# Keys and values shared by all heads, and the pass for the row maximum as pairs of 64-row matmuls

### What does this kernel compute?

```python
def attn(z, wq, wk, wv, fcq_w, fcq_b, fck_w, fck_b, fcv_w, fcv_b, fco_w, fco_b):
    q = z @ wq @ fcq_w + fcq_b
    k = z @ wk @ fck_w + fck_b
    v = z @ wv @ fcv_w + fcv_b
    # split q, k, v into 16 heads of 64
    scores = jnp.einsum('bihd,bjhd->bhij', q, k) / jnp.sqrt(64.0)
    out = jnp.einsum('bhij,bjhd->bihd', jax.nn.softmax(scores, axis=-1), v)
    return out.reshape(b, n, 1024) @ fco_w + fco_b

x = x + 0.5 * ffn(layernorm(x))
x = x + attn(layernorm(x))
x = x + 0.5 * ffn(layernorm(x))
```

### What was edited?

The key projection of each head is multiplied into the query weights (a 64 x 64 matrix for each head, made once), so that all heads of a sequence use the same 64-wide keys `u[1]`, `keys_h` and `keys_up`; the value projection is multiplied into the output weights, so that they share the same values `vv[b]`. These products are made by `attn_weights`, on TensorE in float32, between the blocks of the first feed-forward layer; each of its 14 pieces goes through one bank that ScalarE and VectorE empty. The fills `k` and `v` are gone; the values of the 2 sequences are made ahead of the heads. The maximum pass has 8 tiles of 128 x 1024: each is a pair of 64-row matmuls, one on rows 0 to 63 and one on rows 64 to 127, into two banks, and one reduction over both. The 129-column matmul of the values becomes one of 65 and one of 64 columns into the same columns of PSUM, which the addition `add_acc` on GpSimd did before. The row of maxima reaches `q2` by a DMA, not by VectorE.

```diff
...
-        FILLS = [('q', 0), ('k', 0), ('q', 1), ('m', 0), ('k', 1), ('m', 1), ('m', 2), ('m', 3), ('m', 4), ('m', 5), ('m', 6), ('m', 7), ('m', 8), ('m', 9), ('m', 10), ('m', 11), ('m', 12), ('m', 13), ('m', 14), ('m', 15), ('r', 0), ('v', 0)]
-        PE_FILLS = [([], [0]), ([1, 2], []), ([], []), ([3, 4], [5, 6]), ([7], []), ([8], []), ([9, 10], []), ([], [11]), ([12], [13]), ([14], [15]), ([16], [17]), ([], [18]), ([], [19]), ([], []), ([], [20, 21]), ([], [])]
-        ACT_FILLS = [[0], [1, 2, 3], [4], [], [], [], [5, 6], [], [], [7, 8, 9], [], [10, 11, 12, 13, 14, 15, 16, 17, 18], [], [19, 20], [21], []]
-        DVE_FILLS = [[0, 1, 2], [3, 4], [5, 6], [], [7, 8], [9, 10], [], [11, 12, 13, 14, 15], [16, 17, 18, 19], [], [], [], [20, 21], [], [], []]
+        FILLS = [('q', 0)] + [('m', n) for n in range(JB)] + [('r', 0)]
+        PE_FILLS = [([], [0]), ([], []), ([1], []), ([], [2]), ([3], []), ([], []), ([4], []), ([5], []), ([6], []), ([], []), ([7], []), ([8], []), ([], []), ([9], []), ([], []), ([], [])]
+        ACT_FILLS = [[0], [], [], [], [], [], [], [], [], [], [], [], [], [9], [], []]
+        DVE_FILLS = [[], [0], [1], [2], [3], [], [4], [5], [6], [], [7], [8], [], [], [], []]
 
         PV_AT = [[-7], [-6, -5], [-4], [-3, -2, -1], [], [0], [], [], [1], [2, 3], [4], [], [5], [6], [], [7, 8]]
-        ACC_STEP, ADD_STEP, NORM_STEP = (4, 5, 13)
+        ACC_STEP, NORM_STEP = (4, 9)
         DVE_SPLITS = (10, 13, 15)
 
 
...
+            def max_row(h):
+
+                sp.wait_ge(maxrows_ready, h + 1)
+                sp.dma_start(q2[h % 2][DK:DK + 1, :],
+                             maxrows[h % 2][DK:DK + JB, :]).then_inc(mrow_in, 16)
+
...
-            def add_acc(h):
-
-                pool.wait_ge(acc_out, h + 1)
-                pool.tensor_tensor(acc_sb[:, :, 0:DK], acc_sb[:, :, 0:DK], acc_sb[:, :, DK + 1:VW],
-                                   ALU.add).then_inc(acc_sum, 1)
+            for g in range(TG):
+                s = slice(g * TGW, (g + 1) * TGW)
+                pool.wait_ge(uh_ready, 2 * g + 2)
+                pool.tensor_copy(keys_h[0:DK, s], u[1][0:DK, s]).then_inc(keys_ready, 1)
...
+                elif c <= 3:
+                    act.wait_ge(turned_done, c)
+                    if c == 3:
+                        act.wait_ge(w2l_ready, FB)
+                    act.activation(turned[c - 1], bank[7].rearrange("p (k d) -> p k d", d=DK).unsqueeze(2).to_broadcast(
+                        [P, PAIRS, 2, DK]), ACT.Copy).then_inc(turned_read, 1)
+                elif c <= 7:
+                    act.wait_ge(g_done, c - 3)
+                    act.activation(four_heads(g_h, c - 4), bank[7].rearrange("p (k c) -> p k c", c=P), ACT.Copy).then_inc(gh_split, 1)
...
+                if kind == "q":
+                    hx = column(act, x_, b)
+                    act.activation(hbias[i][:, :], qbias[:, ds(hx, 1)], ACT.Copy).then_inc(hbias_ready, 1)
+                    act.wait_ge(hbias_ready, x_ + 1)
+                    act.wait_ge(q_done, x_ + 1)
+                    act.activation(q1[i], extra(f), ACT.Identity, bias=hbias[i][:, 0:1]).then_inc(q_hi, 1)
                 elif kind == "r":
                     act.wait_ge(maxrows_done, x_ + 1)
+                    wait(act, mrow_in, 16 * (x_ - 1))
...
 
             def copy_acc(h):
 
                 act.wait_ge(pv_done, STEPS * (h + 1))
...
+                    for k in range(PAIRS):
+                        last = pe.transpose(bank[7][:, k * DK:(k + 1) * DK], fqkv_32[:, c, k * P:(k + 1) * P],
+                                            ident[0:DK, 0:DK])
+                    last.then_inc(turned_done, 1)
+                elif c < 7:
+                    if c == 3:
+                        pe.wait_ge(turned_read, 3)
+                    else:
+                        pe.wait_ge(gl_split, c - 3)
+                    for n in range(4):
+                        h = (c - 3) // 2 + 2 * ((c - 3) % 2 * 4 + n)
+                        last = pe.matmul(bank[7][:, n * P:(n + 1) * P], of_head(0, h), of_head(1, h), start=(n == 0),
+                                         stop=True, skip_group_check=True)
+                    last.then_inc(g_done, 1)
+                elif c < 11:
+                    if c == 7:
+                        pe.wait_ge(gl_split, 4)
+                    else:
+                        pe.wait_ge(fo_low, c - 7)
+                    for n in range(4):
...
+            def v_product(b):
+
+                for j in range(JB):
+                    t = slice((b * JB + j) * P, (b * JB + j + 1) * P)
+                    mm3(bank[4 + b][:, j * DK:(j + 1) * DK], xh[:, t], xl[:, t], pwh[:, 2, 0, :], pwl[:, 2, 0, :],
+                        start=(j == 0), inc=v_done if j == JB - 1 else None)
...
+            def shifts(b):
+
+                pe.wait_ge(ul_ready, 4 * b + 3)
...
+                    pe.wait_ge(small_read, 8)
+                for j in range(JB):
+                    t = slice((b * JB + j) * P, (b * JB + j + 1) * P)
+                    dst = bank[6 + b][:, j * H:(j + 1) * H]
+                    pe.matmul(dst, u[0][:, t], shift_h[:, :], start=(j == 0), stop=False, skip_group_check=True)
+                    last = pe.matmul(dst, u[0][:, t], shift_l[:, :], start=False, stop=True, skip_group_check=True)
+                last.then_inc(shift_done, 1)
...
                 wait(pe, s, v)
-                if kind in "qkv":
+                if kind == "q":
                     hx = column(pe, x_, b)
-                if kind in "qk":
-                    w = "qk".index(kind)
-                    uu = u[w][:, b * SEQ + n * TGW:b * SEQ + (n + 1) * TGW]
-                    fh, fl = (m[:, w, :, :, :].rearrange("p h r d -> p (h r d)")[:, ds(hx * P, P)]
-                              for m in (fqk_h, fqk_l))
-                    pe.matmul(dst[:, :], fh, uu, start=True, stop=False)
-                    pe.matmul(dst[:, :], fl, uu, start=False, stop=True).then_inc(qk_done, 1)
-                elif kind == "v":
-                    c = ds(hx * DK, DK)
-                    for j in range(JB):
-                        uu = u[2][:, b * SEQ + j * P:b * SEQ + (j + 1) * P]
-                        pe.matmul(dst[:, j * DK:(j + 1) * DK], uu, fv_h[:, c], start=(j == 0), stop=False,
-                                  skip_group_check=True)
-                        last = pe.matmul(dst[:, j * DK:(j + 1) * DK], uu, fv_l[:, c], start=False, stop=True,
-                                         skip_group_check=True)
-                    last.then_inc(v_done, 1)
+                    gh_, gl_ = (m[:, ds(hx * P, P)] for m in (g_h, g_l))
+                    for c in range(HALVES):
+                        uu = u[0][:, b * SEQ + c * TGW:b * SEQ + (c + 1) * TGW]
+                        half = dst[:, c * TGW:(c + 1) * TGW]
+                        pe.matmul(half, gh_, uu, start=True, stop=False)
+                        last = pe.matmul(half, gl_, uu, start=False, stop=True)
+                    last.then_inc(q_done, 1)
                 elif kind == "m":
-                    ib, half = divmod(n, 2)
-                    if n < 2:
-                        pe.wait_ge(qk_hi, 4 * x_ + 2 * n + 2)
-                        pe.wait_ge(qk_lo, 4 * x_ + 1)
-                    if n == STEPS // 2:
-                        pe.wait_ge(qk_lo, 4 * x_ + 3)
-                    pe.matmul(dst[:, :], q1[i][:, ib * P:(ib + 1) * P], k1[i][:, half * TGW:(half + 1) * TGW],
-                              start=True, stop=True).then_inc(smax_done, 1)
+                    if n == 0:
+                        pe.wait_ge(q_hi, x_ + 1)
+                    for c in range(HALVES):
+                        r = slice(c * DK, (c + 1) * DK)
+                        kk = (u[1], keys_up)[c][r, b * SEQ + c * TGW:b * SEQ + (c + 1) * TGW]
+                        pe.matmul(dst[:, c * TGW:(c + 1) * TGW], q1[i][r, n * P:(n + 1) * P], kk, start=True,
+                                  stop=True).then_inc(smax_done, 1)
                 else:
                     pe.wait_ge(negmax_ready, x_ + 1)
                     pe.matmul(dst[0:DK + JB, 0:P], negmax[i][:, :], ident16[:, :], start=True,
                               stop=True).then_inc(maxrows_done, 1)
 
-            def scores(h, i, s):
...
                 j, half = divmod(s, 2)
                 if s == 0:
-                    pe.wait_ge(qk_lo, 4 * h + 4)
-                    pe.wait_ge(q2_hi, 2 * h + 2)
-                    pe.wait_ge(mrow_ready, h + 1)
+                    pe.wait_ge(q_lo, h + 1)
+                    pe.wait_ge(mrow_in, 16 * (h + 1))
                 wait(pe, exp_done, STEPS * h + s - 1)
-                c, t = slice(j * P, (j + 1) * P), slice(half * TGW, (half + 1) * TGW)
-                pe.matmul(bank[3 + s % 2][:, :], k1[i][:, c], q1[i][:, t], start=True, stop=False)
-                pe.matmul(bank[3 + s % 2][:, :], k2[i][:, c], q2[i][:, t], start=False, stop=True).then_inc(st_done, 1)
-
-            def values(h, i, s):
```

(160 more changed lines are left out.)

349 lines of the change are left out of this document (134 added, 215 removed).

### What did one profiled run look like?

One profiled execution on the slowest core, in us unless ns is written; L12 is line 12 of the kernel. 1 busy time (PEld: TensorE's weight loads), 2 busy tenths in 40 slices (PEclk: granted clock), 3 DMA queues, 4 the chain that ended last, 5 costly groups with the idle time before them and its releaser, 6 DMA issues.

```text
span 1022.4 us, 28246 instructions
## 1 busy us (share of the span) xinstructions
PE 845.6 (83%) x9985; PEld 589.7 (58%) x9985; DVE 828.7 (81%) x1523; ACT 641.9 (63%) x1232; POOL 634.7 (62%) x626
## 2 busy tenths in 40 slices
PE   1199963799999999999999999999999988269970
PEld 1188951256556556555655555555565687269970
DVE  6756585699999999999999999999999866625562
ACT  2276742677777777777777677678777753147640
POOL 4840625378778778777877767777786822470614
PEclk9999986899999999999999999999999998569995
DMA  9843211000000000000000000000000000043222
GB/s 255 217 125 88 74 46 26 0 2 2 2 0 1 0 0 0 0 0 1 1 2 1 0 0 0 0 0 0 0 0 1 2 2 2 29 120 102 72 71 56
DMA packets 50771, 33.15 MB, mean 32 GB/s; under 512 B 5096, under 2 KB 48256, under 8 KB 50704
## 3 DMA queue, kind: packets, MB, share of 16 engines
q1 hardware_dynamic: 46608, 23.83, 8.7%
q0 software_dynamic: 4096, 8.40, 2.9%
HBM read 17.79 MB, written 14.42 MB: 32 GB/s over the span
## 4 chain that ended last, share of the span: by engine, by line
PE 62%; DVE 14%; issue 7%; POOL 7%; ACT 6%; DMA 2%; ACTq 0%; POOLq 0%; DVEq 0%; SPq 0%
PE bank L990 8%; PE bank L991 8%; PE bank L1005 8%; PE duo L974 7%; PE bank L1007 4%; PE bank L974 3%; POOL sorted_in L447 3%; PE bank L741 3%; PE bank L743 3%; PE bank L742 3%; ACT work L670 3%; POOL heads L460 3%; PE bank L834 2%; DVE work L1384 2%; DVE work L1365 2%
## 5 line engine op out<-in xcount | busy, mean ns | idle before, releaser
L515 POOL TENSOR_TENSOR work<-work 128x512 f16<-128x512 f32 x221 | 239.2, 1095 | 127.4 <-ACT work L698 127.4
L1374 DVE TENSOR_REDUCE tilemax<-duo 128x1 f32<-128x512 f32 x320 | 206.3, 673 | 10.6 <-PE duo L974 10.6
L698 ACT ACTIVATE work<-bank 128x512 f32<-128x512 f32 x256 | 152.1, 594 | 97.7 <-PE bank L991 96.1
L990 PE MATMUL bank<-work 128*128 128x512 f16 x512 | 194.7, 380 | 15.8 <-DVE work L1384 14.7
L991 PE MATMUL bank<-work 128*128 128x512 f16 x512 | 194.0, 379 | 0.0
L460 POOL DMA_INDIRECT heads<-sorted_out,slot x64 | 65.3, 1021 | 124.5 <-DMA sorted_out<-work 106.3
L1374 DVE TENSOR_REDUCE tilemax<-bank 128x1 f32<-128x512 f32 x192 | 129.5, 674 | 1.6 <-PE bank L974 0.6
L974 PE MATMUL duo<-work 128*128 128x512 f16 x320 | 122.2, 382 | 1.7 <-DVE work L1361 1.7
L515 POOL TENSOR_TENSOR plow<-xl 128x512 f16<-128x512 f32 x95 | 107.1, 1142 | 19.0 <-ACT xl L698 19.0
L1005 PE MATMUL bank<-work 128*128 128x129 f16 x1024 | 114.4, 220 | 0.4 <-ACT acc_sb L687 0.4
L1262 DVE TENSOR_TENSOR work<-work 128x512 f16<-128x512 f32 x92 | 63.3, 691 | 60.6 <-ACT work L593 59.2
(11 more groups left out here) (229 smaller groups left out, 2438.3 us busy)
## 6 DMA issues: line engine op xcount, KB each, us to landing
heads<-sorted_in SPq DMA_DIRECT2D x44, 128.0 KB, 3.0
sorted_out<-work SPq DMA_DIRECT2D x44, 128.0 KB, 1.8
heads<-ffn_w SPq DMA_DIRECT2D x8, 512.0 KB, 7.3
sorted_in<-work SPq DMA_DIRECT2D x24, 128.0 KB, 2.1
x<-attn_z SPq DMA_DIRECT2D x4, 256.0 KB, 4.3
sorted_in<-heads,slot POOLq DMA_INDIRECT x64, 2.2
heads<-sorted_out,slot POOLq DMA_INDIRECT x64, 2.5
y<-x SPq DMA_DIRECT2D x4, 256.0 KB, 2.4
```

The lines of the kernel that those rows point to most:

```text
L515: pool.tensor_tensor(plow[s % RING], prob[s % RING], hi, ALU.subtract).then_inc(plow_pool, 1)
L698: act.activation(prob[s % RING], bank[3 + s % 2][:, :], ACT.Exp, scale=SCALE).then_inc(exp_done, 1)
L990: pe.matmul(bank[3 + s % 2][:, :], k1[i][:, c], q1[i][:, t], start=True, stop=False)
L1374: dve.tensor_reduce(tilemax[i][:, n:n + 1], extra(f)[:, :], AX.X, ALU.max).then_inc(smax_red, 1)
```

### How long did it take before?

| | |
|---|---|
| time, median of 3 runs | 1020.15 us (1017.1 to 1020.48) |
| the profiled execution's own time | 1024.12 us, span 1022.4 us |
| TensorE matmul busy | 845.6 us (83%) |
| VectorE busy | 828.7 us (81%) |
| ScalarE busy | 641.9 us (63%) |
| GpSimd busy | 634.7 us (62%) |
| mean granted TensorE clock | 0.947 |
| L515, GpSimd, low rest of the exponentials, on `work` | x221, 239.2 us, 1095 ns each |
| L698, ScalarE, exponential, 128 x 512 | x256 on `work`, 594 ns each |
| L591, ScalarE, gelu of a block | 599 ns each |
| L1262, VectorE, low rest of a block's gelu | 691 ns each |
| L1384, VectorE, row of maxima into `q2` | 1039 ns each |

### Did it help?

Run time went up by 9.6%.

The kernel with the change takes 1116.41 us (median of 4 runs, 1113.44 to 1124.02) against 1019.97 us (median of 4, three of them in the table above): by the means 1.0963 times the time before, 95% interval 1.09 to 1.1027. It is slower by 96 us where 55 us were forecast to be saved.

The account below looks back on a forecast made before the run. The prediction took TensorE to bound the heads: 77 us saved there from 1020 us, against 20 us for making the folded weights and a few for the values made ahead, gave 965 us, range 925 to 1007.

Parts of the forecast that it names:

- to gain 77 us: All 32 heads: each falls from 19.6 to 17.2 us, 32 x 2.4 = 77 us saved.
- 20 us plus a few: Front: making the folded weights between the first blocks costs 20 us; the values made ahead add a few.
- nine waits of about 2 us: Front: some nine of 14 folded pieces wait about 2 us each for two emptyings of one bank.
- some matmul time: Front: the folded weights' own matmuls, given no separate size, within the 20 us that includes the waits.
- TensorE's work at 15.6 us a head: Heads: after the change TensorE needs about 15.6 us a head.
- the maximum pass falling from 3.5 to 1.8 us: Heads: the maximum pass falls from 3.5 to 1.8 us if the array's two halves work at once.
- 17.2 us: Time taken for a head after the change, with some cost of changing between half and whole array.
- a wait of 1.07 us: Heads: the wait for the row of maxima stays at 1.07 us, with a DMA in place of VectorE.
- some cost of changing the array's shape: Heads: changing between half and whole array costs something, included in the 17.2 us without its own size.
- the strongest way to slower: Heads: halves don't overlap, 16 shape changes cost 0.16 us each; head 20 us, kernel 1050 us; slower 0.08.
- TensorE bounds the heads: Heads before: TensorE sets the time, busy 37.63 of 39.2 us for two heads (VectorE 37.75).
- VectorE's own work, put at 15 us: Heads: VectorE's work is left near 15 us, with eight double-width reductions at most 1.34 us each.

### Why was the prediction wrong?

The forecast was 965 us (925 to 1007); the kernel takes 1116.4 us. The main cause of the measured outcome is the making of the folded weights between the first layer's blocks, in the order that the change gives it: it moves the first score of the attention by 71 us, from 198.8 to 269.7. The second cause is that the heads, which were to gain 77 us, lost 28. Of the 151 us between forecast and time the heads are the larger part, 105 us, and the front some 49 (71 in place of 22).

**The front.** It was put at 20 us plus a few: nine waits of about 2 us for the one bank through which every piece of the folded weights goes, and "some matmul time", which leaves about 2 us for that. It cost 71 us, 65 of them between the blocks. The waits were sized rightly in sum: TensorE's pauses there add up to 17.8 us, in 13 waits and not nine. The clock was left out, and the matmul time was the term that was mis-sized.

- The clock. Between 90 and 120 us the granted clock is 0.50, the lower of the two levels (1.2 GHz), where the kernel before ran at 1.00. Before and while it fell TensorE paused 0.5 to 2.4 us at nearly every piece, since ScalarE and VectorE empty a piece one block after TensorE makes it. The first 16 matmuls of a block then take 1.68 us (101.41 to 103.09) and not 0.90 (100.85 to 101.75 before), and a piece of the folded weights takes 2.07 us and not 1.08. Emptying the bank one block earlier, with the same work, took the pauses away, held the clock at 1.00 until TensorE was in the one-column products, moved the first score to 233.0 us and the kernel to 1084.3 us. The late emptying and the clock that fell with it are so shown to cost 32 us of the kernel's time (37 us in the profiled executions). The clock's part varies from run to run: in four profiles with this same front the blocks end between 199.5 us (clock 0.84 from 90 to 110 us) and 209.6 us (0.50).
- The matmuls of the folded weights. They take 27 us even without a pause, not about 2, since TensorE had no time to spare in that stage. 14.2 of these are the 96 float32 products with one column: 0.11 us each at full clock and 0.21 at half, to which the clock fell within them, while a 16-bit matmul of 512 columns costs 0.22 at full clock. Leaving 84 of them out, so that the biases of 14 heads are missing from the folded weights, moved the first score by 21.3 us and the kernel to 1099.7 us, with the late emptying still in place.

**The heads: TensorE's work.** The forecast put TensorE's work at 15.6 us a head, with the maximum pass falling from 3.5 to 1.8 us, and took 17.2 us with a wait of 1.07 us and some cost of changing the array's shape. TensorE is busy for 17.48 us in a head at full clock: the work alone fills the 17.2, and this term was 1.9 us too small. The halves of the array do work at once, but a pair of 64-row matmuls costs 0.41 us with the pauses at its two ends, two whole matmuls 0.43; the pass stays at 8 x 0.41 = 3.3 us, which is 1.5 of the 1.9. The Trainium skill, "TensorEngine Tiling (Array Packing)", Key Properties, says that changing the mode drains TensorE; the trace agrees, with 0.09 to 0.1 us lost on each side of a pair. With the pass on the whole array the kernel took 1114.0 us, its interval over that of the change: the pairs bring nothing, but they, the strongest way to slower as the forecast saw it, are not what made the kernel slower either.

**The heads: what sets the period.** The step that failed is "TensorE bounds the heads", carried over to the kernel after: it took the engine with the most work for the period. Before, TensorE and VectorE were both busy for 96% of two heads, so it made no difference. After, neither is: a head is a ring of steps that wait for each other, the scores and exponentials of its first steps, pairs, eight reductions, the row of maxima, the next head's scores. The forecast let the scores' wait of 1.07 us for that row stay, which before came in every second head. That wait all but went (0.2 us in all from 300 to 900 us), and another came: TensorE pauses for 2.02 us in each head until VectorE has the maxima for the row. VectorE's list now has the normalisation of the head before ahead of the last two reductions. It had stood at step 13 before the change; this move was in the diff and was overlooked. VectorE's own work, put at 15 us, was right (14.5). With the normalisation back at step 13 alone the pause fell to 1.46 us, a head took 19.06 us in place of 20.28 on the mean and the kernel 1084.2 us. Of these 1.22 us, 0.56 are the pause and 0.66 the clock, which fell to half in about every second head with the longer pause and not with the shorter.

**What the rest is.** With the bank emptied one block earlier and the normalisation back at step 13 the kernel took 1050.7 us, 1.0278 times the time before. The 30 us or so that stay are the front, 39 us longer (31 of them the matmuls of the folded weights, in good part at half clock in that execution), less 11.5 us that the heads then win. A head stays at 19.06 us where TensorE works for 17.5, and 1.46 of the 1.6 us between them is the pause that is left. Its cause stays open: making the next queries ahead of the first scores won nothing (1120.5 us), since VectorE then waited 1.56 us for the queries in place of 2.06, and 1.37 us in place of 0.66 for the first two pairs. What the DMA of the row costs against VectorE's copy was not tested.

The chance of slower, 0.08, was too small. It hung on one rival, the cost of changing the array's shape, and none of it on the order of the work, which the diff showed for the normalisation.

### What carries over to other kernels?

- When work is put between the blocks of a stage that TensorE fills, count it in full and look at where each piece's emptying stands in the other engines' lists: one block later made TensorE wait at nearly every piece, and its matmuls then took 20 us more at the lower clock, beside 17.8 us of pauses.
- When a change unloads the engines, follow one round of the dependent steps from head to head before dividing work by engines: after it, the order in the lists, not the busiest engine, can set the period.
- Before halves of the array are used among whole matmuls, set the two changes of shape against the matmul that is saved: here 0.41 us stood against 0.43.

### What was not expected of the hardware?

- Half clock came in about every second head where TensorE paused 2.2 us once in a head (400 to 560 us, mean granted clock 0.96), and nowhere in that stretch where the normalisation at step 13 made the pause 1.6 us (1.00). With the pass on the whole array one execution showed both: pauses of 2.00 us with a mean clock of 0.95 from 400 to 540 us, and of 1.83 us with 1.00 from 560 to 640 us.
- The clock also fell in a stretch in which TensorE was listed as busy throughout: 0.66 from 90 to 110 us with the bank emptied early, when it did mostly one-column float32 products.
- The same normalisation of 128 x 512 took 1.56 us (median) on VectorE beside GpSimd's subtractions (one ran from 588.93 to 590.54 us, two subtractions from 587.96 to 590.00) and 0.69 us at step 13, where GpSimd was idle. The Trainium skill, "SBUF — State Buffer", SBUF: two separate sides, says that an operation of VectorE with two inputs in SBUF and one of GpSimd that reads SBUF exclude each other for their whole length; the two times agree with that.
